# Mixer result as heads by tokens, from 64-column weights of two heads side by side

**Profiler page.** How to read it: one execution, slowest core, us unless ns; L and a number is a source line. 1 busy time by engine, 2 the same in 40 slices (tenths; PEclk the granted TensorE clock), 3 DMA queues, 4 the chain that set the end, 5 groups by cost and what they waited for, 6 DMA issues and landing times. The chain is left out here.

```text
span 2150.4 us, 31582 instructions
## 1 busy us (share of the span) xinstructions
PE 1928.4 (90%) x11368; PEld 1599.0 (74%) x11368; DVE 1495.7 (70%) x2217; ACT 1020.3 (47%) x1667; POOL 684.9 (32%) x574
## 2 busy tenths in 40 slices
PE   6989998998998999999999997858897989899897
PEld 5767887887887887887887887746675767676675
DVE  5658878877978977977877875457784564545553
ACT  2446655555655645655555553111102654545453
POOL 3013433333423323333333333210001443434342
PEclk9889999999999999999999998869998999999999
DMA  4001111111111111011011101220001000000000
GB/s 143 11 25 30 43 42 45 31 40 45 30 50 36 30 50 42 23 50 45 21 49 45 28 27 30 89 104 0 0 0 35 1 1 11 1 10 0 11 1 10
DMA packets 89664, 69.23 MB, mean 32 GB/s; under 512 B 5377, under 2 KB 86433, under 8 KB 89249
## 3 DMA queue, kind: packets, MB, share of 16 engines
q1 hardware_dynamic: 89536, 67.43, 10.9%
HBM read 65.06 MB, written 2.36 MB: 31 GB/s over the span
## 5 line engine op out<-in xcount | busy, mean ns | idle before, releaser
L800 DVE SCALAR_TENSOR_TENSOR conv<-piece,w,conv 128x1022 f32<-128x1022 f32 (+2 forms) x480 | 613.6, 1278 | 63.7 <-ACT conv L715 49.4
L77 PE MATMUL piece<-xnT_hi,w_hi 128*128 128x512 f32 x768 | 328.2, 427 | 4.9 <-DVE conv L800 4.1
L79 PE MATMUL piece<-xnT_hi,w_lo 128*128 128x512 f32 x768 | 310.8, 405 | 0.0
L78 PE MATMUL piece<-xnT_lo,w_hi 128*128 128x512 f32 x768 | 309.9, 404 | 0.0
L960 POOL TENSOR_TENSOR rs<-rs,minus_half 128x8 f32<-128x8 f32 x64 | 105.0, 1640 | 592.4 <-DVE rs L876 592.4
L715 ACT ACTIVATE conv<-piece,w 128x1024 f32<-128x1024 f32 x160 | 177.2, 1108 | 178.6 <-PE piece L79 178.6
L1822 DVE TENSOR_REDUCE at_nm<-at_S 128x1 f32<-128x128 f32 (+3 forms) x256 | 119.5, 486 | 189.3 <-PE at_S L1614 188.7
L1742 ACT ACTIVATE at_P<-at_S,at_nm 128x128 f32<-128x128 f32 (+3 forms) x256 | 135.8, 530 | 159.1 <-DVE at_nm L1822 157.9
L726 ACT ACTIVATE conv<-conv 128x1024 f32<-128x1024 f32 x160 | 168.6, 1054 | 38.3 <-DVE conv L800 37.5
L77 PEld LDWEIGHTS piece<-xnT_hi,w_hi 128*128 128x128 f32 x768 | 149.1, 194 | 36.6 <-issue 6.9
L79 PEld LDWEIGHTS piece<-xnT_hi,w_lo 128*128 128x128 f32 x768 | 149.1, 194 | 36.6
(11 more groups left out here) (258 smaller groups left out, 4054.9 us busy)
## 6 DMA issues: line engine op xcount, KB each, us to landing
L<-cs_rows SPq DMA_DIRECT2D x64, 512.0 KB, 5.2
w<-in_w_pack SPq DMA_DIRECT2D x16, 778.0 KB, 4.4
conv<-in_x SPq DMA_DIRECT2D x8, 512.0 KB, 7.1
conv<-in_d_w SPq DMA_DIRECT2D x2, 1024.0 KB
wo<-in_w_out SPq DMA_DIRECT2D x8, 256.0 KB, 4.7
mi_ew<-in_expert_w SPq DMA_DIRECT2D x1, 2048.0 KB
conv<-in_woT SPq DMA_DIRECT2D x1, 2048.0 KB, 16.1
out<-acc SPq DMA_DIRECT2D x4, 512.0 KB, 3.0
```

Source lines behind the costliest of these rows:

```text
L77: pe.matmul(out, w[0], x[0], start=first, stop=False)
L78: pe.matmul(out, w[0], x[1], start=False, stop=False)
L79: return pe.matmul(out, w[1], x[0], start=False, stop=last)
L800: dve.scalar_tensor_tensor(dst, piece[slot][:, :, 0:T - k], tap_w(u, ch, TAPS - 1 - k), dst, ALU.mult, ALU.add)\
```

**Old kernel.**

| what | value |
|---|---|
| time, median of 3 (lowest to highest) | 2154.06 us (2153.51 to 2156.23) |
| profiled execution, its time and its span | 2152.25 us, span 2150.4 us |
| busy over the span: TensorE, VectorE, ScalarE, GpSimd | 1928.4, 1495.7, 1020.3, 684.9 us |
| loads of the rows of L: issues, size, median time to landing | 64, 512 KB, 5.2 us |

**Computes.**

```python
        decay = jnp.exp(dt * A)
        dtx = dt[..., None] * xc

        def step(h, inp):
            dec_t, dtx_t, B_t, C_t = inp
            h = dec_t[..., None, None] * h + dtx_t[..., None] * B_t[:, :, None, :]
            y = jnp.einsum('bhpn,bhn->bhp', h, C_t)
            return (h, y)
...
        _, ys = jax.lax.scan(step, h0, xs)
        y = jnp.moveaxis(ys, 0, 1)
        y = y * jax.lax.rsqrt(jnp.mean(y * y, axis=-1, keepdims=True) + 1e-06)
        y = y * jax.nn.silu(z)
        return y.reshape(B, T, H * P) @ Wout.T
```

**Patch.** TensorE makes y as heads by tokens: for each head, dtx (64 columns) is the weight and L is streamed, then the state S (64 columns) is the weight and C is streamed, summed in the same PSUM bank; head 0 writes partitions 0 to 63 and head 1 partitions 64 to 127. So y isn't turned. The decay of the inter part is put on C by GpSimd, from rows of exp(cs) that are stored to DRAM in the first stage and loaded, broadcast over the partitions, in each step. VectorE multiplies y by the gate, ScalarE squares y out of PSUM, and TensorE sums the squares in the following step with 32-column weights of ones, one group of 32 partitions for each sequence. ScalarE makes a first root from a logarithm and an exponential, GpSimd takes one Newton step of four operations, a DMA stores the roots, two more load them broadcast over the partitions, and GpSimd scales the gated y. The load of the rows of L waits until the sum of squares is made, as the squares lie in L. The last output piece of a trip moves into the first step of the next, two constants are loaded in a later stage, and a table set of ScalarE is loaded by name.

```diff
+            def mean_square(g, c):
+
+
+                wait(pe, s.sq_done, g)
+                wait(pe, s.ms_done, g - 1)
                 for b in range(B):
-                    mm = pe.transpose(bank[3][:, b * 128:(b + 1) * 128],
-                                      y[:, b, :, :].rearrange("p h d -> p (h d)"), m.ident[:, :])
-                mm.then_inc(s.yT_ready, 1)
-
-            def out_last(it, more):
-                n = tail_piece(more)
-                out_piece(it, uses(it, n), CH - 1, n % 2)
+                    mm = pe.matmul(bank[1][b * 32:(b + 1) * 32, 0:128], m.ones2[:, :], squares(c)[:, b, :],
+                                   start=True, stop=True)
+                mm.then_inc(s.ss_ready, 1)
 
...
+                if not first(it, u, c):
+                    mean_square(g, (c - 1) % CH)
...
+                    wait(pe, s.decayed, p * (CH - 1) + c)
                 for b in range(B):
                     for h in range(2):
-                        at = (b * 2 + h) * P
-                        mm = pe.matmul(bank[0][:, at:at + P], L[c % 2][:, h, b, :], dtx[:, b, h, :], start=True, stop=True)
-                mm.then_inc(s.intra_ready, 1)
-
-                if c > 0:
-                    wait(pe, s.S_done, p * (CH - 1) + c)
-                    if c < CH - 1:
-                        wait(pe, s.BT_done, (p * (CH - 1) + c) * 2 + 1)
-                    else:
-                        wait(pe, s.inter_read, p * (CH - 1) + c - 1)
-                    for b in range(B):
+                        mm = pe.matmul(bank[0][h * P:(h + 1) * P, b * 128:(b + 1) * 128], dtx[:, b, h, :], L[c % 2][:, h, b, :],
+                                       start=True, stop=(c == 0))
+                    if c > 0:
                         for h in range(2):
-                            at = (b * 2 + h) * P
-                            mm = pe.matmul(bank[1][:, at:at + P], buf[BC0 + 2 * h][:, b, c * 128:(c + 1) * 128],
-                                           S[:, b, h, :], start=True, stop=True)
-                    mm.then_inc(s.inter_ready, 1)
+                            mm = pe.matmul(bank[0][h * P:(h + 1) * P, b * 128:(b + 1) * 128], S[:, b, h, :],
+                                           buf[BC0 + 2 * h][:, b, q], start=False, stop=True)
+                mm.then_inc(s.y_ready, 1)
...
+            def root(g):
+
+
+                wait(act, s.ms_done, g)
+                wait(act, s.rs_done, g - 1)
+                act.activation(r0[:, :], ms[:, :], ACT.Ln, scale=2.0).then_inc(s.rn_log, 1)
+                wait(act, s.rn_log, g)
+                act.activation(r0[:, :], r0[:, :], ACT.Exp, scale=-0.5).then_inc(s.r0_done, 1)
...
-                wait(act, s.diff_ready, p * CH + c + 1)
+                act.preload_act_table_set("natural_log_exp_and_others")
...
+                if not first(it, u, c):
+                    root(g)
...
-                        wait(act, s.y_done, p * CH + c + 1)
-                        act.activation(sq[:, :, :, :], y[:, :, :, :], ACT.Square).then_inc(s.sq_done, 1)
+                        wait(act, s.y_done, g + 1)
+                        act.activation(squares(c), both(bank[0]), ACT.Square).then_inc(s.sq_done, 1)
...
+            def mean(g):
+
+
+                wait(dve, s.ss_ready, g)
+                wait(dve, s.rs_done, g - 1)
+                dve.tensor_scalar(ms[:, :], bank[1][:, 0:128], 0.5 / P, 0.5e-6, ALU.mult, ALU.add).then_inc(s.ms_done, 1)
...
-                if c > 0:
-                    wait(dve, s.inter_ready, p * (CH - 1) + c)
-                    wait(dve, s.ss_done, p * CH + c)
-                    dve.tensor_tensor(tmp[:, :, :, :], bk[1], spread(tab_of(u, 1, c)), ALU.mult).then_inc(s.inter_read, 1)
-                    wait(dve, s.intra_ready, p * CH + c + 1)
-                    wait(dve, s.inter_read, p * (CH - 1) + c)
-                    dve.tensor_tensor(row4(y[:, :, :, :]), row4(bk[0]), row4(tmp[:, :, :, :]), ALU.add).then_inc(s.y_done, 1)
-                else:
-                    wait(dve, s.intra_ready, p * CH + c + 1)
-                    dve.tensor_copy(row4(y[:, :, :, :]), row4(bk[0])).then_inc(s.y_done, 1)
+                conv_of(0)
+                conv_of(1)
+                wait(dve, s.y_ready, g + 1)
+                dve.tensor_tensor(m.ynT[u][:, :, q], both(bank[0]), m.conv[u][BZ][:, :, q], ALU.mult).then_inc(s.y_done, 1)
...
-                wait(dve, s.sq_done, p * CH + c + 1)
-                dve.tensor_reduce(ss[:, :, :], sq[:, :, :, :], AX, ALU.add).then_inc(s.ss_done, 1)
-                wait(dve, s.ss_done, p * CH + c + 1)
-                wait(dve, s.ysc_done, p * CH + c)
-                dve.tensor_scalar(rs[:, :, :], ss[:, :, :], 1.0 / P, 1e-6, ALU.mult, ALU.add).then_inc(s.eps_done, 1)
...
+            def newton(g):
+
+
+                wait(pool, s.r0_done, g)
+                pool.tensor_tensor(rn[:, :], r0[:, :], r0[:, :], ALU.mult).then_inc(s.rn_chain, 1)
+                wait(pool, s.rn_chain, 3 * g - 2)
+                pool.tensor_tensor(rn[:, :], rn[:, :], ms[:, :], ALU.mult).then_inc(s.rn_chain, 1)
+                wait(pool, s.rn_chain, 3 * g - 1)
+                pool.tensor_tensor(rn[:, :], m.threehalf[:, 0:1].to_broadcast([128, 128]), rn[:, :], ALU.subtract).then_inc(s.rn_chain, 1)
+                wait(pool, s.rn_chain, 3 * g)
+                wait(pool, s.rs_stored, 16 * (g - 1))
+                pool.tensor_tensor(rn[:, :], rn[:, :], r0[:, :], ALU.mult).then_inc(s.rs_done, 1)
+
+            def scaled(g, u, c):
+
+
+                wait(pool, s.rsB_loaded, 32 * g)
+                yn = m.ynT[u][:, :, c * 128:(c + 1) * 128]
+                pool.tensor_tensor(yn, yn, rsB[:, :, :], ALU.mult).then_inc(s.yn_done, 1)
+
+            def decay(p, u, c):
+
+
+                at = conv_tile[u][:, BC0:BC1 + 1:2, :, c * 128:(c + 1) * 128]
+                wait(pool, s.ecs_loaded, 16 * (p * (CH - 1) + c))
+                wait(pool, s.scores_ready, 2 * (p * CH + c) + 2)
+                pool.tensor_tensor(at, at, ecs[:, :, :, :], ALU.mult).then_inc(s.decayed, 1)
...
+            def step(it, p, u, c, more):
+                g = p * CH + c
+                prev = not first(it, u, c)
+                if prev:
+                    newton(g)
+                if c > 0:
+                    decay(p, u, c)
                 if c < CH - 1:
                     differences(p, u, c + 1)
+                    wait(pool, s.diff_sub, g + 2)
+                    wait(pool, s.dtx_done, g + 1)
+                    pool.tensor_tensor(dtx2[:, :, :, :], dtx[:, :, :, :], spread(tab_of(u, 1, c)), ALU.mult)\
+                        .then_inc(s.dtx2_done, 1)
+                    causal(c + 1)
+                    if c > 0:
+                        wait(pool, s.S_done, p * (CH - 1) + c)
+                        pool.tensor_tensor(Sdl[:, :, :, :], S[:, :, :, :], spread(tab_of(u, 2, c)), ALU.mult)\
+                            .then_inc(s.sdl_done, 1)
                 elif more:
                     differences(p + 1, 1 - u, 0)
-
-                if ahead:
-                    wait(pool, s.diff_sub, p * CH + c + 2)
-                wait(pool, s.eps_done, p * CH + c + 1)
-                pool.tensor_tensor(rs[:, :, :], rs[:, :, :], m.minus_half[:, 0:8].rearrange("p (b h) -> p b h", b=B), ALU.pow).then_inc(s.rs_done, 1)
-                if ahead:
-                    causal((c + 1) % CH)
-                wait(pool, s.rs_done, p * CH + c + 1)
-                pool.tensor_tensor(y[:, :, :, :], y[:, :, :, :], spread(rs[:, :, :]), ALU.mult).then_inc(s.ysc_done, 1)
+                    wait(pool, s.diff_sub, g + 2)
+                if prev:
+                    scaled(g, u if c else 1 - u, (c - 1) % CH)
+                if c == CH - 1 and more:
+                    causal(0)
 
             def trip(it, last=False):
                 for u in range(2):
                     p = 2 * it + u
                     for c in range(CH):
-                        step(p, u, c, not (last and u))
+                        step(it, p, u, c, not (last and u))
                         if c == 1 and not (last and u):
                             tabs(p + 1, 1 - u, 4 * it + 2 * (u + 1))
+                if last:
+                    newton(PAIRS * CH)
+                    scaled(PAIRS * CH, 1, CH - 1)
...
+            def load_cs(g):
+
+                p, c = g // CH, g % CH
+                if g >= 2:
+                    sp.wait_ge(s.ss_ready, g - 1)
                 sp.dma_start(L[c % 2][:, :, :, :], rows_dram[2 * p:2 * p + 2, :, c * 128:(c + 1) * 128].partition_broadcast(128))\
                     .then_inc(cs_loaded[c % 2], 16)
 
+            def load_ecs(p, c):
+
+                wait(sp, s.decayed, p * (CH - 1) + c - 1)
+                sp.dma_start(ecs[:, :, :, :], erows_dram[2 * p:2 * p + 2, :, c * 128:(c + 1) * 128].partition_broadcast(128))\
+                    .then_inc(s.ecs_loaded, 16)
+
+            def spread_roots(g):
+
+
+                sp.wait_ge(s.rs_done, g)
```

(166 more changed lines are left out.)

132 lines of the change are left out of this document (63 added, 69 removed).

**Predicted.** TensorE was taken to bound the chunk steps; 1.9 us a step less 0.6 for late results gave 78 us over 60 steps, with 20 added at the end: 2154 - 78 + 20 = 2096, stated as 2090 us, range 2045 to 2150.

**Effect.** The kernel now needs 2.5% less time.

The changed kernel takes 2100.66 us (median; 2089.82 to 2107.98) beside 2153.78 us for the kernel before on the same chip: ratio 0.9749, 95% interval 0.9717 to 0.978, about 53 us less. The profiled execution after is one of the slower ones (2107.98 us, span 2106.2), so the traces differ by 44.2 us.

The account below looks back on a forecast made before the run.

Parts of the forecast that it names:

- TensorE sets the pace: In the mixer's chunk steps, 20.0 us each, TensorE was taken as the limit: busy 283.3 of 300 us, VectorE 241.1.
- TensorE's 1.9 us a step: Net TensorE saving in a chunk step: 1.1 and 1.7 us gained, less about 0.3 for sums and 0.6 for form changes.
- 0.6 us for late results: In each chunk step, 0.6 us of the saving was taken back for late GpSimd or DMA results.
- VectorE's 1.8 us a step: VectorE loses the reduction and the inter part's products and additions, about 1.8 us a step, so it does not take over.
- Two heads side by side at 0.06 us a record instead of 0.12: Intra and inter products with 64-column weights on different partition halves: 28.4 records a step at 0.06 us, saving 1.7 us.
- The turning of y, 1.1 us a step with its waits: Taken from TensorE in 40 chunk steps: 27.5 us busy and 16.8 us idle ahead of it, 1.1 us a step.
- 78 us less in 60 steps: Saving over the chunk steps with projections: 1.3 us times 60 steps, 78 us.
- 20 us more at the end: The last four steps, without projections, lay the root chain bare, about 5 us each: plus 20.
- The way to be slower: GpSimd's chain of sum, root, Newton, decay and differences ends 2 us a step late: 2200 us; chance of slower 0.13.

**Why the prediction was right in its sum and wrong in its cause.**

I had forecast 2090 us (2045 to 2150), faster; the kernel takes 2100.66 us instead of 2153.78, ratio 0.9749. The main cause of the gain is the work taken from VectorE in each chunk step: the product of the inter part with its table, the sum behind it and the reduction of the squares. Adding 128x512 reductions on constants to VectorE in the changed kernel, 97.4 us in 60 steps of the 117.5 that it had lost, took the ratio from 0.9749 to 0.9957, 45 of the 53 us. Leaving out the product and seven eighths of the reduction in the kernel before (the sum stayed, as a copy of the same length) shortened VectorE's busy time by 61.4 us in those steps and brought 37 us (ratio 0.9829), with all of TensorE's work in place. The work taken from TensorE is the smaller cause: the kernel before with half of its intra and inter products left out gave 26 us (ratio 0.988).

The step that failed is the first: "TensorE sets the pace", because it was busy 283.3 of 300 us. From it followed that the whole of TensorE's 1.9 us a step was counted as kernel time, less 0.6 us for late results, and VectorE's 1.8 us a step as nothing. TensorE was 94% busy in the steps (1110.1 of 1179.3 us) and still gave back little of what it was relieved of. Its weight loads were busy 960.4 us, 81%, about as much as VectorE with 947.5 us, 80%. By the Trainium skill, "Perfetto Trace Analysis", Identifying the Most-Contended Engine, the busy share of matmuls is no good measure of how close a kernel is to its limit, as matmuls are pipelined, and the busy share of the weight loads is one to use instead. The runs here agree that the 94% misled, a reading I hadn't made. But 81% and 80% don't rank the two engines either; added and removed work does. Over the 60 steps between the first and the 61st exponential, a microsecond of work was worth:

| engine | kernel changed | work, us | steps, us | steps for 1 us |
|---|---|---|---|---|
| VectorE | before, operations shortened | -61.4 | -31.4 | 0.51 |
| VectorE | changed, reductions added | +97.4 | +43.5 | 0.45 |
| TensorE | before, half of intra and inter products left out | -76.0 | -19.2 | 0.25 |
| TensorE | changed, one head's products after the other's | +56.9 | +10.8 | 0.19 |
| TensorE | changed, four transposes added to a step | +13.2 | +3.5 | 0.27 |

Each row compares one trace with one trace, and executions of one kernel differ by some 20 us (2140.63 to 2162.69 us for the kernel before), so the last two rows can't be told from nothing, and the third is rough. The times say the same in coarser form: 37 us (26 to 48) and 45 us for VectorE's rows, 26 us (16 to 35), 7 us and 4 us for TensorE's, the last two with overlapping intervals. In the third row the intra and inter products shrank by 93.8 us of busy time, but TensorE's whole by 76.0: its other matmuls took longer, at a granted clock of 0.97 instead of 0.99. What that slower stretch cost wasn't isolated.

Neither engine sets the pace alone. They hand each other the projection pieces (two PSUM slots), the scores, the values and, through ScalarE, the squares, in a fixed order, so each waits in part for the other. The change took 117.5 us from VectorE and 86.6 us from TensorE in these steps. By the table that is worth 53 to 60 us and 16 to 23 us, 69 to 83 together (an estimate); measured were 63.4 us. What eats the rest wasn't isolated, nor was the new order of instructions on the engines, nor the 26.5 us that TensorE had idled ahead of the turning of y; with most of VectorE's work put back, all of these and TensorE's relief together made 19.9 us in the 60 steps. How much of VectorE's price comes from the place of its operations, between y and the squares that TensorE waits for, and how much from their amount, stays open too: each run changed both. So does why VectorE's making of w_lo, in which nothing was changed, took 55.5 us in the kernel before, 46.3 with VectorE relieved and 43.7 in the changed kernel.

Point by point:

- Two heads side by side at 0.06 us a record instead of 0.12: right, the 32 records of the y products in a step take 1.96 us (0.061 each), and 3.29 us when the heads' products follow one another. By the Trainium skill, "TensorEngine Tiling (Array Packing)", Key Properties, different tiles can run their weight loads and matmuls in parallel; the two timelines agree. The price of 1.7 us a step that I gave this was TensorE time, and I counted it in full as kernel time. With the heads' products one after the other the kernel took 2110.25 us, ratio 0.9781: the pairing is worth about 7 us, and the intervals overlap.
- The turning of y, 1.1 us a step with its waits: four transposes of a constant added to each step, without the waits, cost 4 us in all (ratio 0.9768 instead of 0.9749), with overlapping intervals.
- The sizes of the work taken away were about right. Of the net 1.9 us a step, 0.4 were idle time ahead of the turning; the busy part, 1.5 us, measured 1.44 (86.6 us in 60 steps). VectorE's 1.8 us measured 1.96 (117.5 us). What was wrong is what they were worth.
- 0.6 us a step taken back for late GpSimd results: the waits are there, 66.7 us in 60 steps, 1.1 us each. But with the decay of C moved ahead of the Newton step on GpSimd they vanished and the 60 steps took 2.0 us longer, as TensorE's waits for convolutions rose from 8.5 to 41.2 us and for the squares from 12.4 to 33.4 us. A wait in the trace was not time to be gained.
- 78 us less in 60 steps: 63.4 us in the trace. The sum came near by luck: TensorE's time was priced too high, in full, and VectorE's too low, at nothing, and the two nearly cancel.
- 20 us more at the end, about 5 us in each of the last four steps, as these have no projections to hide the roots: 18.1 us in the trace, but not there. From the 61st exponential to the last squares it was 57.3 instead of 56.4 us. The chain lies bare behind them, once: from the last squares to the next stage's first load it is 24.9 instead of 11.2 us, with TensorE idle for 11.05 us ahead of the last output piece. That the sum of this term came near is luck too.
- The way to be slower, results from GpSimd 2 us a step late: they were late by 1.1 us a step.

**What to carry to other kernels.**

An engine that is 94% busy need not be the one that sets the pace. Where two engines hand each other buffers in a fixed order, find what a microsecond on each is worth, by adding known work to one at a time, before designing a change for either. A wait that the trace shows, removed, can turn up in full behind the next result; look at whether the engine that makes that next result is ahead or behind. A chain through DRAM that hides behind projections inside the loop comes out bare behind the last step (here 11 us); count it there.

**What the runs showed of the hardware.**

Of the y products (64-column weights, 128 streamed columns), four records begin every 0.22 us where neighbours use different halves of the array, and two where they use the same half: 32 records took 1.96 and 3.29 us. The two kernels differ in the order of these instructions alone.

In the last steps TensorE ran at the lower of its two clocks for a time. Windows of the changed kernel, 20 us each (clock is the third number from the end):

```profile
1200.00:1220.00 20.00, 18.65 (x132) 15.61 (x132) 16.49 (x19) 12.62 (x16) 10.58 (x11) 1.00 0.28 80
...
1300.00:1320.00 20.00, 15.29 (x85) 12.75 (x85) 4.85 (x8) 3.00 (x5) 5.54 (x7) 0.67 0.05 14
1320.00:1340.00 20.00, 8.95 (x32) 6.81 (x32) 1.49 (x3) 0.62 (x2) 2.97 (x5) 0.68 0.43 135
```

The two levels are 2.4 GHz, a granted clock of 1.00, and 1.2 GHz, 0.50. TensorE's matmuls in the timeline of the changed kernel, behind the idle 11.05 us:

```profile
1336.24 1.06 PE L585 MATMUL piece<-wo,conv 128*128 128x256 f32 x2
...
1337.10 1.06 PE L585 MATMUL piece<-wo,ynT 128*128 128x256 f32 x2
...
1339.64 0.59 PE L585 MATMUL piece<-wo,conv 128*128 128x256 f32 x2
...
1340.07 0.59 PE L585 MATMUL piece<-wo,ynT 128*128 128x256 f32 x2
```

The output products begin 0.85 us apart for two records at first, with a granted clock of 0.50 (1335.26 to 1339.64 us), and 0.43 us apart from 1339.64 on, with 1.00. Just ahead of the idle stretch it was 0.92 (1322.22 to 1324.21). So this exposed chain cost more than its own length: the last output piece took 1335.26 to 1341.10, 5.8 us, where the kernel before took 1385.14 to 1388.83, 3.7 us, at 1.00 and after a wait of under a microsecond. The clock was also low at other places near the end, in both kernels (0.67 from 1340 to 1360 us in the kernel before, 0.50 from 1317.83 to 1322.22 in the changed one), so it explains only this piece's 2.1 us of the loss, and no run shows that the idle time lowered it.
